# Where the maxima and scales of x and of the context are taken, and when the first weight pieces are loaded, in a fused decoder layer

**Profiler page.** The page is one execution under the profiler, slowest core; times in us unless marked ns, Lnnn a source line. Parts: engine busy times, 40 slices in busy tenths (PEclk is TensorE's granted clock), DMA queues, the critical chain, the costliest instruction groups (busy, mean ns, idle before and its releaser), DMA issues. The chain is left out here.

```text
span 1059.6 us, 20436 instructions
## 1 busy us (share of the span) xinstructions
PE 938.1 (89%) x7237; PEld 655.1 (62%) x7237; DVE 767.8 (72%) x1445; ACT 619.0 (58%) x1741; POOL 456.3 (43%) x808
## 2 busy tenths in 40 slices
PE   0886899999999999977778899999999999999995
PEld 0754677767777777754434566666666666666663
DVE  7986888888979797987746466756575675657554
ACT  0767789998998998997567663322322232332131
POOL 0014323232323232333347655758566575856420
PEclk9998899999999999998888999999999999999998
DMA  9697646665676767662079845534454553454000
GB/s 363 187 178 162 108 68 133 116 134 114 135 162 120 142 119 175 125 155 68 19 219 266 224 112 130 135 100 116 120 130 110 125 138 93 118 127 116 20 13 28
DMA packets 67095, 138.35 MB, mean 131 GB/s; under 512 B 4817, under 2 KB 37649, under 8 KB 61617
## 3 DMA queue, kind: packets, MB, share of 16 engines
q1 hardware_dynamic: 66992, 137.04, 55.0%
HBM read 103.38 MB, written 16.86 MB: 113 GB/s over the span
## 5 line engine op out<-in xcount | busy, mean ns | idle before, releaser
L666 ACT ACTIVATE probs<-ps_s,neg_bias 128x256 f32<-128x256 f32 x512 | 236.8, 483 | 41.1 <-DVE neg_bias L900 40.0
L196 PE MATMUL ps_s<-w_qkv,stack_room 128*128 128x512 f16 (+3 forms) x1536 | 230.7, 303 | 12.2 <-DVE gated L1507 12.1
L196 PEld LDWEIGHTS ps_s<-w_qkv,stack_room 128*128 128x128 f16 x1536 | 144.1, 99 | 101.9 <-issue 8.6
L216 POOL TENSOR_TENSOR stack_room<-stack_room 128x1024 f16<-128x1024 f32 (+1 forms) x66 | 141.2, 2145 | 143.6 <-ACT stack_room L212 117.8
L893 DVE TENSOR_REDUCE row_max<-ps_s 128x4 f32<-128x1024 f32 x128 | 156.2, 1221 | 59.4 <-PE ps_s L453 58.4
L1341 PE MATMUL ps_h<-y_hi,w_qkv 128*128 128x256 f16 x704 | 158.4, 273 | 0.0
L1341 PE MATMUL ps_h<-y_lo,w_qkv 128*128 128x256 f16 x704 | 158.4, 273 | 0.0
L476 PE MATMUL ps_p<-x_halves,w_qkv 128*128 128x256 f16 x1344 | 156.8, 273 | 1.4 <-DVE qk L906 1.4
L476 PEld LDWEIGHTS ps_p<-x_halves,w_qkv 128*128 128x128 f16 x1344 | 131.9, 98 | 17.1 <-DVE qk L906 1.9
L1544 DVE SCALAR_TENSOR_TENSOR g<-h,ffn_scal,ps_h 128x256 f32<-128x256 f32 x88 | 41.9, 476 | 133.4 <-ACT h L1411 133.4
L1411 ACT ACTIVATE h<-ps_h 128x256 f32<-128x256 f32 x88 | 33.6, 382 | 148.0 <-PE ps_h L1341 148.0
(11 more groups left out here) (210 smaller groups left out, 1577.3 us busy)
## 6 DMA issues: line engine op xcount, KB each, us to landing
stack_room<-qk SPq DMA_DIRECT2D x90, 256.0 KB, 6.2
x_halves<-in_ctx_gate SPq DMA_DIRECT2D x16, 1024.0 KB, 9.4
xT<-in_ctx_gate SPq DMA_DIRECT2D x16, 1024.0 KB, 7.2
w_chunk<-in_wffn SPq DMA_DIRECT2D x8, 1056.0 KB, 12.4
toeplitz<-filt_halves_dram SPq DMA_DIRECT2D x8, 1024.0 KB
w_qkv<-toeplitz SPq DMA_DIRECT2D x32, 256.0 KB, 4.7
late_pieces<-in_wpieces SPq DMA_DIRECT2D x7, 768.0 KB, 7.6
y1T<-in_wproj SPq DMA_DIRECT2D x5, 1024.0 KB, 15.3
```

The source lines that it names most:

```text
L196: ins = pe.matmul(t["ps_s"][:, n % 2, mb * P:D], x[:, h % 2, cols].rearrange("p g i j -> p (g i j)"), t["toep"][:, h % TOEP_SLOTS, half, 0 ...
L216: return pool.tensor_tensor(t["prod_lo"][:, h % 2, at], t["prod"][:, h % 2, at], t["prod_hi"][:, h % 2, at], ALU.subtract)
L666: ins = act.activation(probs[:, slot % 4, w, s, :], ps_s[:, 2 * (slot % 2) + w, s, :], ACT.Exp, bias=neg_bias[:, slot % 2, w, s:s + 1], sc ...
```

**Old kernel.**

- time, median of 3 runs: 1063.89 us (1062.82 to 1064.08)
- the profiled execution's own time: 1061.45 us
- its span in the profile: 1059.6 us
- busy, share of the span: PE 938.1 us (89%), DVE 767.8 (72%), ACT 619.0 (58%), POOL 456.3 (43%)
- granted TensorE clock, mean: 0.973
- DMA: 138.35 MB, mean 131 GB/s
- HBM read: 103.38 MB

**Task.**

```python
attn1 = softmax(q1 @ k1.T / scale); attn2 = softmax(q2 @ k2.T / scale)
x = layernorm(x + ((attn1 - lam * attn2) @ v) @ o_w.T)
kv = x[:, :, :, None, :] * ctx[:, :, None, :, :]      # heads of 8 channels
y = irfft(rfft(kv) * rfft(k)) + kv * skip            # causal convolution
x = layernorm(x + einsum("bhijl,bhil->bhjl", y, ctx))
x = layernorm(x + ffn(x))                            # w1, w3, w2 quantised to -s, 0, s
```

**Modification.** The absolute maximum over all of x is replaced by three: one for batch 0, one for batch 1 (both taken in the prologue) and one for batches 2 to 7 (taken in step 0, in the slots where the context maxima were). The score scales, the attention unscale and the scale of the split are kept for each of the three groups. x is loaded once, batches 2 to 7 into the tile that later holds the transposed result. The context maxima are spread over steps 1 to 7, so the context scale is multiplied into the context columns on ACT, filter by filter, and no longer into the transposed result. The low half of the output weights moves from POOL to DVE. The first three pieces of feed-forward weights are all loaded in the last attention step. Small plumbing is left out of the diff.

```diff
+FIRST_X_HI_SLOTS, FIRST_X_LO_SLOTS = (11, 12), (13, 15)
+LATE_X = B - 2
+X_MAX_SLOTS, X_ROW_SLOT, X_PUT_SLOT, X_TAKE_SLOT, X_SCALE_SLOT = (3, 4, 5, 6, 7, 7), 8, 9, 9, 10
 CTX_CHUNKS = 8
-CTX_MAX_AT = ((0, 4), (0, 6), (0, 8), (0, 10), (0, 13), (0, 14), (1, 0), (1, 1))
-CTX_SUM_AT, CTX_ROW_AT, CTX_PUT_AT, CTX_TAKE_AT, CTX_SCALE_AT = (1, 2), (1, 3), (1, 3), (1, 4), (1, 4)
+CTX_MAX_AT = ((1, 2), (2, 2), (3, 2), (4, 2), (5, 2), (6, 2), (7, 1), (7, 3))
+CTX_LOAD_AT = ((0, 3), (1, 1), (2, 1), (3, 1), (4, 1), (5, 1), (6, 1), (6, 3))
+COLS_SLOT = 10
+CTX_SUM_SLOT, CTX_ROW_SLOT, CTX_PUT_SLOT, CTX_TAKE_SLOT, CTX_SCALE_SLOT = 4, 5, 6, 6, 7
 V_LO_SLOTS, UNSCALE_SLOT = (1, 2), 4
-OUT_HI_SLOTS, OUT_LO_SLOTS = (6, 10), (7, 11)
+OUT_HI_SLOTS, OUT_LO_AT = (6, 8), ((0, 14), (1, 2))
-    ((True, False, {3: 0, 5: 1}, 9, (), (), (), (), ()),
+    ((True, False, {3: 0, 5: 1}, 13, (), (), (), (), ()),
-PHASES = (slice(CK, CK1 + 1), slice(CQ2, CK2 + 1), slice(CV, CO + 1))
+PHASES = (slice(CX, CK1 + 1), slice(CK, CK2 + 1), slice(CV, CO + 1))
...
+        x_at = lambda n: xT[:, n, :] if n < 2 else t["y1T"][:, n, :]
+        scale_of_x = lambda n: t["scale"][:, (CX, CX1)[n]:(CX, CX1)[n] + 1] if n < 2 else x_scale[:]
-        ctx_chunk = lambda c: t["y1T"][:, c + 1, :] if 0 < c < CTX_CHUNKS - 1 else resid[:].rearrange("p s n -> p (s n)")
+        ctx_chunk = lambda c: xT[:, c % 2, :]
...
-                if c == CTX_CHUNKS - 1:
-                    sp.wait_ge(cmax_done, 1)
-                elif c:
-                    sp.wait_ge(t["w_lo_ready"], part_count((c + 1) // 2, NBLK - 1))
+                if c < 2:
+                    sp.wait_ge(x_lo_ready, 4)
+                else:
+                    sp.wait_ge(cmax_done, c - 1)
...
-                sp.wait_ge(x_lo_ready, (B + 1) * 2)
+                sp.wait_ge(cmax_done, CTX_CHUNKS)
                 for h in range(2):
                     sp.dma_start(t["gate_rows"][h], gate_source(d, h)).then_inc(t["gate_rows_loaded"][h], 16)
                 sp.wait_ge(chunk_summed, B * 3)
-                sp.dma_start(t["first_pieces"], d["wpieces"][0]).then_inc(t["piece_loaded"][0], 16)
+                for c in range(PIECE_SLOTS):
+                    sp.dma_start(t["first_pieces"][c], d["wpieces"][c]).then_inc(t["piece_loaded"][c], 16)
...
-                    wait_alone(sp, x_hi_ready, n * 2, passed)
-                    wait_alone(sp, x_lo_ready, n * 2, passed)
-                    wait_alone(sp, xT_loaded, 16 * n, passed)
-                    sp.dma_start(xT[:, par, :], d["xT"][:, ds((n + 1) * (KC * S), KC * S)]).then_inc(xT_loaded, 16)
                     wait_alone(sp, chunk_summed, n * 3, passed)
                     sp.dma_start(w_chunk[:], d["wffn"][:, :, ds(n * CHUNK, CHUNK)]).then_inc(chunk_loaded, 16)
                 for blk in range(NBLK):
-                    if now == FIRST and blk == 2:
-                        load_ctx(CTX_CHUNKS - 1)
+                    if (b, blk) in CTX_LOAD_AT:
+                        load_ctx(CTX_LOAD_AT.index((b, blk)))
...
-            sp.dma_start(filt, d["filt"]).then_inc(filt_loaded, 16)
-            sp.dma_start(lam[:], d["lam"].rearrange("(o h) -> o h", o=1).broadcast_to([P, H])).then_inc(lam_loaded, 16)
-            for k in range(X_PIECES):
-                sp.dma_start(x_stage[:, x_piece(k)], d["xT"][:, x_piece(k)]).then_inc(x_loaded[k], 16)
-            for i in range(5):
+            def load_x(n):
+                if n >= 2:
+                    sp.wait_ge(t["w_lo_ready"], part_count(n // 2, NBLK - 1))
+                sp.dma_start(x_at(n), d["xT"][:, n * KC * S:(n + 1) * KC * S]).then_inc(x_loaded[n], 16)
+
+            def load_weight(i):
                 sp.dma_start(staged(i), d["wproj"][:, i, :]).then_inc(w_loaded[i], 16)
-            sp.dma_start(xT[:, 1, :], d["xT"][:, KC * S:2 * KC * S]).then_inc(xT_loaded, 16)
-            sp.dma_start(w_chunk[:], d["wffn"][:, :, 0:CHUNK]).then_inc(chunk_loaded, 16)
-            load_ctx(0)
-            sp.wait_ge(t["w_lo_ready"], part_count(1, NBLK - 1))
-            sp.dma_start(staged(5), d["wproj"][:, 5, :]).then_inc(w_loaded[5], 16)
-            for c in (1, 2):
-                load_ctx(c)
-            sp.wait_ge(filt_lo_ready, 1)
-            sp.dma_start(d["filt_halves"].rearrange("a f n -> f a n"), filt_halves).then_inc(filt_stored, 16)
-            for blk in range(NBLK):
+
+            def stack_copies(blk):
                 sp.wait_ge(qk_lo, NBLK + blk + 1)
                 for row, halves in enumerate(STACK_HALVES):
                     sp.dma_start(stack[HD * row:HD * row + HD, blk, :, :, :, :], qk_at(blk)[:, halves, :, :]).then_inc(stacked[blk], 16)
-            for c in range(3, CTX_CHUNKS - 1):
-                load_ctx(c)
+
+            load_x(0)
+            sp.dma_start(filt, d["filt"]).then_inc(filt_loaded, 16)
+            sp.dma_start(lam[:], d["lam"].rearrange("(o h) -> o h", o=1).broadcast_to([P, H])).then_inc(lam_loaded, 16)
+            for i in range(4):
+                load_weight(i)
+            load_x(1)
+            load_weight(4)
+            sp.dma_start(w_chunk[:], d["wffn"][:, :, 0:CHUNK]).then_inc(chunk_loaded, 16)
+            sp.wait_ge(t["w_lo_ready"], part_count(1, NBLK - 1))
+            load_weight(5)
+            load_x(2)
+            load_x(3)
+            sp.wait_ge(filt_lo_ready, 1)
+            sp.dma_start(d["filt_halves"].rearrange("a f n -> f a n"), filt_halves).then_inc(filt_stored, 16)
+            stack_copies(0)
+            stack_copies(1)
+            for n in range(4, B):
+                load_x(n)
+            stack_copies(2)
+            stack_copies(3)
...
+                            pe.wait_ge(x_scales_ready, 1)
-                            pe.wait_ge(out_lo_ready, 2)
-                            pe.wait_ge(ctx_scale_ready, 1)
+                            pe.wait_ge(t["w_lo_ready"], QK_PARTS + 4)
+                    if now == FIRST and slot == X_ROW_SLOT:
+                        pe.wait_ge(v_ready, SB)
+                        pe.wait_ge(xmax_ready, 1)
+                        pe.matmul(ps_g[0:1, 0:P], x_max[:, LATE_X:LATE_X + 1], ident[:], start=True, stop=True, is_transpose=True,
+                                  skip_group_check=True).then_inc(x_row_done, 1)
+                    if now == FIRST and slot == X_TAKE_SLOT:
+                        pe.wait_ge(ones_ready, 1)
+                        pe.wait_ge(x_put, 1)
+                        pe.matmul(ps_g[:, P:P + 1], ones[0:1, :], x_row[:], start=True, stop=True, skip_group_check=True).then_inc(x_take_done, 1)
+                    if now == LAST and slot == CTX_ROW_SLOT:
                         pe.wait_ge(cmax_ready, 1)
-                        pe.matmul(ps_g[0:1, 0:P], ctx_max[:, CTX_CHUNKS:CTX_CHUNKS + 1], ident[:], start=True, stop=True, is_transpose=True,
+                        pe.matmul(ps_p[0:1, 1, 0:P], ctx_max[:, CTX_CHUNKS:CTX_CHUNKS + 1], ident[:], start=True, stop=True, is_transpose=True,
                                   skip_group_check=True).then_inc(ctx_row_done, 1)
-                    if (b, slot) == CTX_TAKE_AT:
-                        pe.wait_ge(ones_ready, 1)
+                    if now == LAST and slot == CTX_TAKE_SLOT:
                         pe.wait_ge(ctx_row_ready, 1)
-                        pe.matmul(ps_g[:, P:P + 1], ones[0:1, :], ctx_row[:], start=True, stop=True, skip_group_check=True).then_inc(ctx_all_done, 1)
+                        pe.matmul(ps_p[:, 1, P:P + 1], ones[0:1, :], ctx_row[:], start=True, stop=True, skip_group_check=True).then_inc(ctx_all_done, 1)
                     if now == LAST and slot == WALL_SLOT:
...
+            def load_scales(group):
+
+                out = []
+                for w in range(2):
+                    reg = act.alloc_register(f"score_scale{group}{w}")
+                    act.reg_load(reg, t["score_scale"][0:1, 2 * group + w:2 * group + w + 1].bitcast(I32))
+                    out.append(reg)
+                return out
 
             def split_x(n, par, k):
-                act.wait_ge(xT_loaded, n * 16)
+                act.wait_ge(x_loaded[n], 16)
                 wait(act, v_done, (n - 1) * SB)
-                act.activation(x_hi[:, par, x_part(k)], xT[:, par, x_part(k)], ACT.Copy, scale=x_scale).then_inc(x_hi_ready, 1)
+                if n >= 2:
+                    act.wait_ge(x_scales_ready, 1)
+                act.activation(x_hi[:, par, x_part(k)], x_at(n)[:, x_part(k)], ACT.Copy, scale=scale_of_x(n)).then_inc(x_hi_ready, 1)
-                act.wait_ge(ctx_scale_ready, 1)
                 second = q % 2
                 pair = t["y1T"][:, q - second:q - second + 2, :].rearrange("p q (c r s) -> p (q c) r s", c=KC // 2, r=2)
-                act.activation(pair[:, 2 * k:2 * k + 2, second, :], ps_g[:].rearrange("p (c s) -> p c s", c=2),
-                               ACT.Copy, scale=t["ctx_scal"][:, 0:1]).then_inc(yT_ready, 1)
```

(156 more changed lines are left out.)

50 lines of the change are left out of this document (24 added, 26 removed).

**Effect.** The kernel now needs 0.88% less time.

The changed kernel takes 1052.8 us (median of 8 runs, 1050.99 to 1060.82); the kernel before took 1063.13 us (8 runs, 1062.17 to 1064.08). The ratio is 0.9912, 95% interval 0.9897 to 0.9928. The profiled execution took 1050.99 us, with a span of 1049.2 us, 10.4 us less than the 1059.6 of before.

A forecast was written before the change was run, and what follows sets the result against it. Each touched stretch had its own limit: the prologue's load-to-first-matmul chain, waits in step 0, nearly full DVE, ACT and PE from step 1, a load at the convolution. 7 + 6 - 3 + 4 - 1 = 13 us gave 1051; predicted 1050 us, 1039 to 1060.

The forecast's parts named there:

- Prologue: Before step 0: with only batch 0 ahead of the weights, loads and PE's start come 9 to 10 us sooner; 7 us gained.
- the two maxima of 3.5 us: Prologue: maxima of the fourth weight and batch 1 (2.29 and 1.21 us) now stand inside the weight splits, giving part back.
- Step 0: First attention step: ACT's 5.3 us wait for x and POOL's 3 us scaling go, some DVE work is added; 6 us gained.
- 2 us of DVE work: Step 0: given back, with a chain of some ten small DVE operations added and six of eight 1.21 us maxima staying.
- Steps 1 to 7: From step 1 on: one more 1.21 us DVE maximum a step, two register loads in step 2; 3 us charged.
- Start of the convolution: 8.81 us wait on context columns: loading weight pieces before gains 4 us; column scaling on ACT costs about 1 us.
- The rival: Every step: late split of batch 2 and extra DVE maxima delay about 2 us; with column scaling, 1068 us; slower 0.05.

**Why the prediction was right, and which of its terms were not.**

The forecast was 1050 us (1039 to 1060), as a sum of 13 us gained; 10.3 us were. The direction, the three places of the gain and the total were right. Of the four terms only that of step 0 was near. The prologue gained half of its term, and the start of the convolution two thirds more. The charge for steps 1 to 7 came out to the microsecond, but as the sum of a gain and a loss that were not forecast. That the total is within 3 us is partly luck.

**The main cause.** The kernel is faster because loads that others had to wait for were taken out of the way at three places. First, x is no longer read whole ahead of the weights. With the 4 MB load and its four maxima put back into the changed kernel, the first slot of the attention comes 10.0 us later and the kernel takes 1064.9 us, as much as before the change (ratio 1.0014, 0.9985 to 1.0043). Second, x of batch 2 is already there in step 0. That alone, added to the kernel before, brings it from 1063.2 to 1060.5 us and shortens steps 0 and 1 by 4.6 of the 7.1 us that the change gains there. Third, two weight pieces load in the last step. With these two late again the changed kernel takes 1060.8 us instead of 1052.8, and its first 28 units of convolution 94.9 us instead of 84.9. These sizes don't add up to 10.3 us. The change also gives time back, in the prologue, where only 3.4 us reach step 0, and in the last step (5.4 us); and with the pieces late those 28 units are 5.4 us longer than they were before the change, which no run explains.

**Prologue: forecast 7 us, measured 3.4.** PE's first matmul did come 9.4 us sooner (21.37 for 30.72 us), as forecast. The failed step was to take PE's start as the measure of when the attention starts, less the two maxima of 3.5 us. (By its own terms this gives 5.5 to 6.5 us and not 7.) What starts the attention is a DVE operation, the low half of the fifth q/k pair, followed by a nearly constant 9.4 to 9.9 us of stack copies and first scores. Between the first scale and that operation's end DVE took 22.2 us before (24.74 to 46.95) and 25.5 after (17.52 to 43.06). The extra time is batch 1's maximum of 1.22 us, waits of 0.84, 0.95 and 0.22 us for ACT where before there was one of 0.19, and some small scale operations. The fourth weight's maximum, which the forecast charged too, is not extra: it stood in this stretch before as well (at 26.06 us). Also, the first weight maximum came 7.2 us sooner and not 9 to 10: DVE reached it at 10.30 us, after 3.23 us of waiting for the load, although x of batch 0 was there at 4.62. So 7.2 us less 3.3, less the 0.5 us from that operation to the first row maximum, are the 3.4.

**Step 0: forecast 6 us, measured 5.0.** The 5.3 us wait of ACT on the load of x was real and is gone: the slot with it went from 11.3 to 5.2 us. POOL's scaling of the output weights, forecast at 3 us, shows in another slot that fell from 6.1 to 3.5 us, though no run moved it alone. Mis-sized was what is given back, forecast as 2 us of DVE work. The scale of the late batches needs a maximum over the partitions, and TensorE in its program order stands 2.99 us on DVE's part of it and then runs 24 projection matmuls in 4.82 us instead of 2.78; the two slots around it grew from 6.6 to 10.9 us. Step 0 also varies: in four more kernels with the same step 0 it took 62.2 to 65.0 us, so the gain is 2.4 to 5.3 us, and the profile of the changed kernel, its fastest run, is near the upper end.

**Steps 1 to 7: charged 3 us, measured 3.0, by luck.** The charge was for one 1.21 us maximum in each nearly full step. Steps 2 to 5 last 55.7 us with and without it, so it costs nothing there; DVE has that slack, and the register loads in step 2 cost nothing either. Step 1 gained 2.1 us; that the context maxima and the like exchange moved out of it is the likely reason, but no run took them apart. Step 6 gained 0.3. All the loss is in the last step, 46.6 to 52.0 us, where no projection of a next batch runs and each slot is short (many of them 2.5 to 3 us): two maxima add 2.1 us there and the exchange between partitions 2.9 (without it the step takes 49.1 us). One slot into which the column scaling falls is 0.8 us longer. In three kernels with this last step unchanged it took 53.4 to 53.6 us, so in other executions some 7 us are lost there. The forecast read the load of DVE off a full step and didn't look at the last one.

**Start of the convolution: forecast 4 - 1 = 3 us, measured 5.0.** The chain stood on transfers there, 8.81 us on the columns and 12.47 on gate rows, and no longer does; the forecast counted the first of the two waits alone. The column scaling, charged 1 us, costs 1.0 at most: without it units 0 to 28 took 83.9 us instead of 84.9, and in another kernel that has it 83.3.

**The rival.** It said that DVE's extra maxima and the late split would delay every step by 2 us. Steps 2 to 5 didn't grow by 0.1 us.

**What to carry to other kernels.**

Before charging a small operation to an engine that is 90% busy, compare the lengths of whole steps: here a 1.2 us maximum was free in a full step and cost about 1 us in the last, thinner one. Put work that can go anywhere into the steps in which another engine sets the pace. When a load is taken off the front of a prologue, find the operation that releases the next stage, here DVE's low half before the stack copies, and not the first matmul: what reaches the end is what reaches that operation. A round trip from TensorE to another engine and back, between two program-ordered matmuls, was paid twice here: once as the wait (2.72 us), and again as matmuls at the lower clock (four in 1.03 us for 0.61). And one profile of a kernel is one execution: before a microsecond is read off a stage, compare that stage in kernels that don't touch it.

**What the runs showed of the hardware.**

The same instructions took different times from run to run after the change, and the TensorE clock is what differs. Slot 7 of the last step, with the same instructions, lasted 5.86 us in the profile of the changed kernel and 7.43 with the whole of x put back; in both PE had just stood 2.72 us. Stretches of those two kernels (us, busy per engine, then granted clock, DMA share, GB/s):

```profile
472.00:474.00 2.00, 2.00 (x10) 1.80 (x11) 0.42 (x1) 0.26 (x2) 0.29 (x1) 0.50 0.98 214
474.00:476.00 2.00, 2.00 (x8) 0.87 (x7) 2.00 (x6) 1.56 (x6) 0.42 (x1) 0.65 0.96 328
476.00:478.00 2.00, 2.00 (x20) 0.84 (x21) 1.40 (x8) 0.97 (x5) 0.29 (x1) 1.00 1.00 412
```

```profile
484.00:486.00 2.00, 1.86 (x9) 1.66 (x10) 0.36 (x2) 0.40 (x2) 0.29 (x1) 0.50 0.92 199
486.00:488.00 2.00, 2.00 (x7) 0.88 (x6) 2.00 (x6) 1.41 (x4) 0.42 (x1) 0.50 0.97 336
488.00:490.00 2.00, 2.00 (x6) 0.76 (x5) 1.55 (x8) 1.11 (x6) 0.29 (x1) 0.50 1.01 415
490.00:492.00 2.00, 2.00 (x20) 0.72 (x18) 0.00 (x0) 0.00 (x0) 0.00 (x0) 0.82 0.93 381
```

The granted clock is 0.50, the 1.2 GHz level, after the wait in both. PE resumed at 471.99 us in the first and at 484.14 in the second. In the first the clock is back at 1.00 (2.4 GHz) in the stretch from 476 us; in the second it is still 0.50 in the stretch from 488, and 0.82 in the one from 490. Two more kernels that don't touch this slot took 7.34 and 7.51 us for it. Step 0 varied likewise: 62.4, 63.9, 62.2, 63.0 and 65.0 us in five kernels whose step 0 is the same.

The Trainium skill, page "TensorE: Matmul & The Clock Gate", Part 1, says that the number of slow matmuls at a kernel's start varies between runs of one kernel. The traces show such a variation in mid-kernel: 5.86 against 7.43 us for one slot.

The 8 runs of the changed kernel spread over 9.8 us (1050.99 to 1060.82) where the 8 of before spread over 1.9. In the experiments 21 runs of the kernel before spread over 5.2 us, and the kernel without the exchange in the last step still over 8.1 in 4 runs. So the new waits of PE may widen the spread, but no run isolated it.
